# Moving two shifts of a projection stage to GpSimd, and finishing the last pair of tiles among the next sequence's first tiles

**Trace summary.** One profiled execution on the slowest core, in us unless ns is written; L12 is line 12 of the kernel. 1 busy time (PEld: TensorE's weight loads), 2 busy tenths in 40 slices (PEclk: granted clock), 3 DMA queues, 4 the chain that ended last, 5 costly groups with the idle time before them and its releaser, 6 DMA issues. The chain is left out here.

```text
span 2602.2 us, 46157 instructions; the slowest of 8 cores (2587.8 to 2602.2 us)
## 1 busy us (share of the span) xinstructions
PE 2296.7 (88%) x14634; PEld 1033.9 (40%) x14634; DVE 1846.1 (71%) x2547; ACT 1768.4 (68%) x1828; POOL 617.0 (24%) x554
## 2 busy tenths in 40 slices
PE   5989997888786989999979899999988778999997
PEld 2434443333233434444434344444432344444443
DVE  5568786778678687888757455555545869887884
ACT  2289997889846666555321899999996668556541
POOL 1100002333356011434541000000002610233345
PEclk9999998999987999999989999999999989999999
DMA  8634433445434311222264100000011431112112
GB/s 172 122 114 132 146 129 128 146 139 175 174 134 138 114 49 57 74 81 78 79 171 97 39 18 18 18 18 15 17 50 62 162 130 57 57 65 73 70 69 81
DMA packets 78691, 238.82 MB, mean 92 GB/s; under 512 B 8064, under 2 KB 20480, under 8 KB 78208
## 3 DMA queue, kind: packets, MB, share of 16 engines
q0 software_dynamic: 43776, 126.36, 16.1%
q1 hardware_dynamic: 34688, 109.51, 13.1%
HBM read 210.94 MB, written 42.21 MB: 97 GB/s over the span
## 5 line engine op out<-in xcount | busy, mean ns | idle before, releaser
L801 ACT ACTIVATE s_pt<-psc,s_bnd 128x1024 bf16<-128x1024 f32 x1024 | 1055.7, 1129 | 113.7 <-PE psc L477 108.2
L500 PE MATMUL psa<-s_pt,s_vsb 64*128 64x512 bf16 x4056 | 668.0, 382 | 60.1 <-DVE s_ivfm L700 51.5
L1226 PE MATMUL psc<-s_w2q,s_gact 128*128 128x512 fp8e4 x2048 | 454.3, 382 | 0.0
L477 PE MATMUL psc<-s_qk 64*128 64x512 bf16 x2048 | 409.3, 382 | 28.6 <-ACT s_pt L801 18.5
L1505 ACT ACTIVATE s_gact<-s_hb,cb_sb,cw_sb 128x512 bf16<-128x512 bf16 x256 | 187.5, 802 | 277.2 <-DVE s_hb L1295 277.2
L414 PE MATMUL psb<-s_xn,s_xqfm 64*128 64x512 bf16 x1752 | 351.0, 382 | 24.8 <-DVE s_bnd L664 24.7
L500 PEld LDWEIGHTS psa<-s_pt,s_vsb 64*128 64x128 bf16 x4056 | 188.5, 94 | 338.9 <-issue 309.0
L1551 POOL CAST s_gact<-s_yi 128x1024 bf16<-128x1024 int16 x128 | 182.5, 1452 | 587.9 <-DVE s_yi L1359 587.9
L1226 PEld LDWEIGHTS psc<-s_w2q,s_gact 128*128 128x128 bf16 x2048 | 201.8, 99 | 244.4 <-issue 6.3
L1191 PE MATMUL psa<-s_xqfm,s_w1g 128*128 128x512 bf16 x1024 | 243.4, 390 | 18.2 <-DVE s_sgb L1351 8.8
L627 DVE RECIPROCAL s_ivfm<-s_ivfm 128x512 f32<-128x512 f32 x64 | 214.1, 3346 | 33.2 <-DMA s_ivfm<-sums 33.0
(11 more groups left out here) (136 smaller groups left out, 2742.9 us busy)
## 6 DMA issues: line engine op xcount, KB each, us to landing
s_wst<-w_t POOLq DMA_DIRECT2D x64, 1024.0 KB, 7.3
s_w1g<-w1q SPq DMA_DIRECT2D x64, 512.0 KB, 3.2
s_wst<-x SPq DMA_DIRECT2D x32, 512.0 KB, 5.4
s_ivfm<-sums SPq DMA_DIRECT2D x128, 128.0 KB, 3.1
s_xb<-x SPq DMA_DIRECT2D x32, 512.0 KB, 4.3
x2scr<-s_xb SPq DMA_DIRECT2D x32, 512.0 KB, 2.7
s_x2b<-x2scr POOLq DMA_DIRECT2D x16, 1024.0 KB, 5.3
out<-s_x2b POOLq DMA_DIRECT2D x32, 512.0 KB, 3.8
```

Source lines behind the costliest of these rows:

```text
L477: ins = t_.matmul(scp[t % 2][:, h * 512:(h + 1) * 512], kbuf(p)[r, kt * 128:kt * 128 + 128], qbuf(p)[r, qb * 512:qb * 512 + 512], start=Tr ...
L500: ins = t_.matmul(acc[:, h * 512:(h + 1) * 512], v_weights(t, h, rows), exps(t)[rows, h * 512:(h + 1) * 512], start=(kt == 0 and r == 0), ...
L801: a.activation(exps(t), scp[t % 2][:], AF.Exp, bias=small(p, 13)).then_inc(ex)
L1226: ins = t.matmul(fps[:, f0:f0 + 512], gact[:, g0:g0 + 128], w2q[:, c * D + nb * 512:c * D + (nb + 1) * 512], start=(c == 0), stop=(c == HC ...
```

**Old kernel.**

| what | value |
|---|---|
| time, median of 3 runs | 2601.75 us (2600.53 to 2682.12) |
| the profiled execution: its own time / its span | 2603.74 us / 2602.2 us |
| spans of the cores | 2587.8 to 2602.2 us |
| granted TensorE clock, mean of each core | 0.960 to 0.967 |
| PE busy | 2296.7 us (88%) |
| DVE busy | 1846.1 us (71%) |
| ACT busy | 1768.4 us (68%) |
| POOL (GpSimd) busy | 617.0 us (24%) |

**Reference program.**

```python
# x: (16, 2048, 1024)
def attn(x):                       # 16 heads of 64
    q, k, v = heads(x, wq, bq), heads(x, wk, bk), heads(x, wv, bv)
    att = softmax(q @ k.T / 8) @ v
    return merge(att) @ wo.T + bo

def act_quant(x):
    scale = 127.0 / clip(max(abs(x), axis=-1), 1e-05)
    return clip(round(x * scale), -128, 127) / scale

def ffn(x):                        # w1: 4096x1024, w2: 1024x4096, both made ternary
    h = act_quant(x) @ ternary(w1).T
    h = silu(depthwise_conv1d(h, conv_w, conv_b))      # 3 taps over time
    return act_quant(h) @ ternary(w2).T

x = x + layernorm(attn(layernorm(x)))
x = x + layernorm(ffn(layernorm(x)))
```

**Patch.** In the projection stage both shifts (minus mean times inverse deviation, one number per row) are computed on GpSimd right behind the power they need; the residuals of the last two tiles and the casts of the last three go to DVE. In the first sequence's network the residual of one pair is placed behind a cast on GpSimd. The last pair of that network is finished (statistics, power, affine, norm, residual, store) in between the next sequence's tiles 4 to 8, and the early statistics, powers and offsets of the next sequence's four first tiles come one or two steps later. The second sequence's network has no successor and keeps its own ending.

```diff
@@ _attention: gpsimd
-        powers(g, EARLY, NT)
+        if s:
+            powers(g, EARLY, EARLY + 3)
+            last_power()
+            powers(g, EARLY + 3, EARLY + 4)
+            last_tile(0)
+            powers(g, EARLY + 4, EARLY + 5)
+            last_tile(1)
+            powers(g, EARLY + 5, NT)
+        else:
+            powers(g, 0, NT)
@@ _attention: vector, in the loop over tiles
+            if s and i == 4:
+                last_stats()
+            if s and i == 5:
+                last_affine()
@@ _attention: scalar
-        normed(a, EARLY, NT)
+        if s:
+            normed(a, EARLY, EARLY + 3)
+            last_norm()
+            normed(a, EARLY + 3, NT)
+        else:
+            normed(a, 0, NT)
@@ _projection: vector
+        def residual(k):
+            v.wait_ge(y1, k + 1)
+            v.wait_ge(x_in[k % 4], 16 * (k // 4 + 1))
+            v.tensor_tensor(xbuf(k), xbuf(k), half(yq, k), ALU.add).then_inc(x2d)
+
+        def cast(k):
+            v.wait_ge(rnd, k + 1)
+            v.wait_ge(tr, k - 1)
+            v.wait_ge(cst, k)
+            v.tensor_copy(half(xqt, k), half(qi, k)).then_inc(cst)
...
-            if 2 <= i <= NT + 1:
-                k = i - 2
-                v.wait_ge(pwb, k + 1)
-                v.scalar_tensor_tensor(col(k, 36), col(k, 32), -1.0, col(k, 35),
-                                       ALU.mult, ALU.mult).then_inc(shb)
             if 3 <= i <= NT + 2:
                 bound(i - 3)
-            if i < NT:
-                v.wait_ge(pwa, i + 1)
-                v.scalar_tensor_tensor(col(i, 16), col(i, 12), -1.0, col(i, 15),
-                                       ALU.mult, ALU.mult).then_inc(sha)
+            if NT - 3 <= i - 4 < NT:
+                cast(i - 4)
             if i == 0:
                 before.last_outputs(v)
             if 1 <= i <= NT:
-                v.wait_ge(x2d, i)
+                v.wait_ge(x2d, min(i, NT - 2))
+                if i - 1 >= NT - 2:
+                    residual(i - 1)
+                    v.wait_ge(x2d, i)
                 stats(xbuf(i - 1), i - 1, 20, stb)
@@ _projection: gpsimd
-        for i in range(NT + 4):
-            if 1 <= i <= NT:
+        for i in range(NT + 1):
+            if 1 <= i <= NT - 2:
                 k = i - 1
                 g.wait_ge(y1, k + 1)
                 g.wait_ge(x_in[k % 4], 16 * (k // 4 + 1))
@@
                 g.tensor_tensor(col(i, 15), col(i, 14), sb["nhalf"][:, 0:1],
                                 ALU.pow).then_inc(pwa)
-            if i >= 4:
+                g.wait_ge(pwa, i + 1)
+                g.tensor_scalar(col(i, 16), col(i, 12), col(i, 15), -1.0,
+                                ALU.mult, ALU.mult).then_inc(sha)
+            if 4 <= i < NT + 1:
@@
                 g.tensor_tensor(col(k, 35), col(k, 34), sb["nhalf"][:, 0:1],
                                 ALU.pow).then_inc(pwb)
+                g.wait_ge(pwb, k + 1)
+                g.tensor_scalar(col(k, 36), col(k, 32), col(k, 35), -1.0,
+                                ALU.mult, ALU.mult).then_inc(shb)
@@ _p5_ffn: vector
-                if P >= 16 and P % 4 == 0 and P != NP and (P - 16) // 4 < (NQ if after else NQ - 1):
+                if P >= 16 and P % 4 == 0 and P != NP and (P - 16) // 4 < NQ - 1:
                     affine((P - 16) // 4)
...
-                if P >= NP and P % 4 == 3 and (P - 15) // 4 < (NQ if after else NQ - 1):
+                if P >= NP and P % 4 == 3 and (P - 15) // 4 < NQ - 1:
                     stats((P - 15) // 4)
...
-                if after and P == NP + 6:
+                if after and P == NP + 8:
                     for i in range(after.early):
                         after.stats(v, i)
-                if after and P == NP + 8:
+                if after and P == NP + 9:
                     for i in range(after.early):
                         after.offset(v, i)
             if after:
-                after.vector(v)
+                after.vector(v, lambda: stats(NQ - 1), lambda: affine(NQ - 1))
                 middle.vector(v)
@@ _p5_ffn: scalar
-                if P >= 16 and P % 4 == 0:
+                if P >= 16 and P % 4 == 0 and not (after and P == NP + LAG + 1):
                     norm((P - 16) // 4)
...
-                after.scalar(a)
+                after.scalar(a, lambda: norm(NQ - 1))
@@ _p5_ffn: gpsimd
+            def last_tile(j):
+                add_tile(NQ - 1, j)
+                store(NQ - 1, j)
...
-                if P > NP and P % 4 == 1 and (after or P < NP + LAG + 2):
+                if NP + 1 < P < NP + LAG + 2 and P % 4 == 1:
                     residual((P - 17) // 4)
                 for W in rounded_at(P):
                     cast(W)
...
-                if 17 <= P < NP and P % 4 == 1:
+                if 17 <= P <= NP + 1 and P % 4 == 1:
                     residual((P - 17) // 4)
...
-                if after and P == NP + 7:
+                if after and P == NP + 9:
                     after.powers(g, 0, after.early)
             if after:
-                after.gpsimd(g, out_st)
+                after.gpsimd(g, out_st, lambda: rsqrt(NQ - 1), last_tile)
```

More of the change, by code:

```diff
@@ L308, in powers, with gpsimd @@
                             ALU.pow).then_inc(pw)
-    def gpsimd(g, out_stored=None):
+    def gpsimd(g, out_stored=None, last_power=None, last_tile=None):
         def load_w(k):
@@ L640, in last_outputs, with vector @@
         scale(v, 31)
-    def vector(v):
+    def vector(v, last_stats=None, last_affine=None):
         def qk_evac(n):
@@ L790, in normed, with scalar @@
                          scale=lncol(i, 15)).then_inc(xnd)
-    def scalar(a):
-        normed(a, EARLY, NT)
+    def scalar(a, last_norm=None):
+        if s:
[4 more added lines that the diff above has]
+            normed(a, 0, NT)
         for t in range(T):
@@ L1571, in last_rsqrt, with add_tile, store @@
                                 ALU.pow).then_inc(pw)
+            def add_tile(q, j):
+                g.wait_ge(x2_in, 16 * (q + 1))
+                g.wait_ge(idn, 2 * q + j + 1)
+                g.tensor_tensor(x2b[:, j * D:(j + 1) * D], x2b[:, j * D:(j + 1) * D],
+                                fsb[:, j * D:(j + 1) * D], ALU.add).then_inc(fin)
+            def store(q, j):
+                g.wait_ge(fin, 2 * q + j + 1)
+                g.dma_start(rows(dr["out"], q, j), x2b[:, j * D:(j + 1) * D]).then_inc(out_st, 16)
             def residual(q):
-                g.wait_ge(x2_in, 16 * (q + 1))
                 for j in range(2):
[L1576 to L1581, removed]
+                    add_tile(q, j)
                 for j in range(2):
-                    g.wait_ge(fin, 2 * q + j + 1)
-                    g.dma_start(rows(dr["out"], q, j), x2b[:, j * D:(j + 1) * D]).then_inc(out_st, 16)
+                    store(q, j)
+            def last_tile(j):
+                add_tile(NQ - 1, j)
+                store(NQ - 1, j)
             for P in range(NP + LAG + 3):
-                if P > NP and P % 4 == 1 and (after or P < NP + LAG + 2):
+                if NP + 1 < P < NP + LAG + 2 and P % 4 == 1:
                     residual((P - 17) // 4)
@@ L1592, in _ @@
                     load_x2((P - 14) // 4)
-                if P >= 15 and P % 4 == 3 and (P - 15) // 4 < (NQ if after else NQ - 1):
+                if P >= 15 and P % 4 == 3 and (P - 15) // 4 < NQ - 1:
                     rsqrt((P - 15) // 4)
-                if 17 <= P < NP and P % 4 == 1:
+                if 17 <= P <= NP + 1 and P % 4 == 1:
                     residual((P - 17) // 4)
@@ L1599, in _ @@
                     last_rsqrt(1)
-                    store(NQ - 1)
+                    store(NQ - 1, 0)
+                    store(NQ - 1, 1)
                 if after and P == NP + 4:
```

**After the run.** Faster: a run takes 1.6% less time than it did.

The kernel after takes 2562.85 us (median) against 2601.57 us before, a ratio of 0.9844 with a 95% interval of 0.9825 to 0.9863: about 40 us, or 1.6%, faster.

The account below looks back on a forecast made before the run. The prediction took VectorE to bound the kernel in the projection stage, with GpSimd the limit after the change. Two stages gave 32 us, the sequence change 3 us, the residual nothing: 35 us, so 2567 us, between 2547 and 2592 us.

Parts of the forecast that it names:

- VectorE bounds the stage, and its multiply is held by GpSimd's add.: Projection stage: VectorE takes 6.96 us a tile, 1.22 us of it a 128x1 multiply held off by GpSimd's 2.35 us add.
- A tile gains about 1.0 us, 12 us per stage.: Projection stage: with both shifts off VectorE a tile gains about 1.0 us, over some 13 tiles 12 us per stage.
- GpSimd becomes the limit at 5.7 to 5.9 us a tile.: Projection stage: GpSimd's 4.5 us tile plus two shifts, estimated at 0.55 us each, and waits becomes the limit.
- The forecast way to the slower side: Projection stage: shifts cost GpSimd 1.04 us each, its tile grows to about 7.2 us, the kernel ends near 2609 us.
- 4 us of tail per stage: Projection stage's end: last two adds and last casts on VectorE, no held-off shifts, save 4 us that TensorE waits for.
- The last pair among the next tiles: 3 us.: Start of the second sequence: finishing the last pair among the first tiles gains 3 us net.
- The two terms: Start of the second sequence: TensorE's 10.20 us idle time goes, but the pair's work delays first tiles by 6 to 7 us.
- The residual behind a cast frees nothing that TensorE waits for.: Network: placing GpSimd's residual of one pair behind a cast frees nothing TensorE waits for, so no gain.
- The sum, 35 us: Whole kernel: 32 us from two projection stages and 3 us from the change of sequence.

**Why the prediction was right, and what it missed.**

The kernel became 1.6% faster, 2562.85 us, where 2567 us was forecast with a range of 2547 to 2592 us. **The main cause: in the projection stage a tiny VectorE operation on two tensors (scalar_tensor_tensor, 128x1) stood still whenever GpSimd's 2.35 us residual add was running, and VectorE was what set the stage's pace.** Writing that operation with one tensor and a per-row scalar, still on VectorE, took its median from 1208 to 214 ns and the kernel from 2601 to 2579 us, 22 us. Moving it to GpSimd, as the change does, with the last tiles' adds and casts on VectorE, gave 33 us by itself (ratio 0.9872, 0.9845 to 0.9899), of which 29.6 us (mean of the cores) stand in the stage, against 22.2 us for the other form alone. How the 7.4 us between the two divide between the shifts off VectorE and the moved adds and casts was not tried.

That the add held the multiply can be seen on all cores of the kernel before: of the 256 multiplies that follow the second statistics, 227 began while an add was running, and all of these but one ended 12 to 20 ns after the add did. It was not the add alone: 16 more, two on each core, began 0.15 us into GpSimd's 1.04 us cast, took 0.90 us and ended 10 to 14 ns after the cast. The other 13 had neither beside them and took 159 or 160 ns.

The Trainium skill says of this, in SBUF — State Buffer, section "Who interferes with whom", that a VectorE instruction with two SBUF inputs contends with a GpSimd instruction that reads SBUF, and that one with at most one SBUF input outside the two-port modes does not. The trace agrees on both: up to 2252 ns for the first form, 213 to 216 ns for the second, beside the same add.

Step by step:

- *VectorE bounds the stage, and its multiply is held by GpSimd's add.* Right. The multiply ended at the moment when the add ended; changing the form alone removed the wait.
- *A tile gains about 1.0 us, 12 us per stage.* Right in size: the stretch of projection matmuls became 11.4 us shorter per stage (mean of the cores). Part of it is luck: the 6.96 us from which the forecast started is one of the longer tiles, the mean was 6.65 us; the mean after, 5.58 us, is about as much below the forecast's 5.7 to 5.9 us.
- *GpSimd becomes the limit at 5.7 to 5.9 us a tile.* Wrong in detail. The shift cost GpSimd 0.265 us, not the 0.55 us taken over from the power, and a wait of 0.17 us. One tile read in the second stage took 5.42 us; VectorE has no idle time in it that the timeline marks, and GpSimd has half a microsecond. The forecast way to the slower side, 1.04 us for each shift, was four times too dear.
- *4 us of tail per stage, from the last two adds and the last casts on VectorE and from shifts that are no longer held.* Right in size: 3.9 and 3.0 us from the last projection matmul to the network's first. The reason is only in part shown: with the shifts' form changed alone and no add or cast moved, the same stretch became 3.6 and 4.7 us shorter. The adds on VectorE took 1.42 us instead of the 1.24 us read from the kernel's end, against 2.35 us on GpSimd.
- *The last pair among the next tiles: 3 us.* Right in sum, by luck in its terms: with this part changed alone the kernel took 4 us less (ratio 0.9985, 0.9974 to 0.9995). The two terms were both too big by a few us, and the errors took each other away: TensorE's gap shrank by 7.7 us, not 10.20 us, because ScalarE's copies now end it, and the new work among the first tiles cost 2.6 us, not 6 to 7 us.
- *The residual behind a cast frees nothing that TensorE waits for.* Wrong, and the one real miss: with this order changed alone, in both networks, the ratio was 0.9959 (0.9942 to 0.9976), and the ends of the two networks became 8.0 us shorter. The step that failed put this term at nothing and gave no row for it. In the kernel before, two folds of VectorE at that place (the larger of two halves of a tensor, so each on two tensors) took 2.65 and 2.57 us beside GpSimd's adds instead of 0.69 us; TensorE waited 3.32 us for them and then ran 16 matmuls in 6.10 us instead of 3.62 us. It is the same cause as in the projection stage, which the prediction named there and not here.

The sum, 35 us against some 40 us measured, came out near partly by luck: the missed 8 us were offset in part. The projection gave 29.7 us instead of 32, and the slowest core, which sets the time, gained 39.5 us where the mean core gained 45.5 us in the two profiled executions; in the other executions on record this difference is about 3 us and not 6.

The low clock behind TensorE's wait for the two folds can be read from the granted clock of the kernel before in the 8 us from 1265 us (columns: stretch, its length, busy us of PE, weight load, DVE, ACT and POOL, then PEclk as a share of full speed, DMA share, GB/s):

```profile
1265.00:1273.00 8.00, 7.75 (x29) 4.07 (x30) 4.14 (x8) 0.00 (x0) 3.41 (x3) 0.62 0.33 131
```

Ahead of it TensorE had been idle for 3.32 us, and the granted clock is 0.62 of 2.4 GHz on the mean, so mostly at 1.2 GHz. In the kernel after, without that idle time, the same 16 matmuls took 3.62 us and the granted clock is 1.00 in the 8 us from 1243.2 us.

**What to carry to other kernels.**

When a small operation has a spread of durations, as 159 to 2252 ns here, compare its end with the ends of the other engine's long operations: a held operation shows as a long one, not as idle time. Before moving it to another engine, try another form of it in place, which here gave three quarters of the stage's gain (22.2 of 29.7 us) at no cost to GpSimd. And once one pair of operations is seen to hold each other, search the whole trace for the same pair, also where the engine that loses the time is not the busy one, and search the kernel after as well: a move that frees one operation can put another one beside the same add, as the next section shows.

**What the runs showed of the hardware.**

- A shift of 128x1 on GpSimd (tensor_scalar) took 0.265 us, half the time of a power of the same size (0.55 us).
- The one-tensor form is not always free of the wait. In the kernel after, GpSimd's adds now run beside a small chain of VectorE, and a tensor_scalar on 128x4 there took up to 2403 ns where it takes 223 ns otherwise, while on 128x1 it was never held in the runs here (216 ns at most):

```profile
L1300 DVE TENSOR_SCALAR s_kc<-s_m,iwcol_sb x8: 221/223/2403, 925.0 to 2483.0; 128x4 f32<-128x4 f32 x8
L1303 DVE TENSOR_TENSOR s_kc<-s_kc x8: 161/164/2191, 925.3 to 2485.5; 128x4 f32<-128x4 f32 x8
```

  That the width of 4 is what makes the difference was not tried by itself.
- This hold has a price in the kernel after. The scales that TensorE needs next are computed ahead of these two, but VectorE's copy of TensorE's result stands behind them in its list:

```profile
1247.37 2.40 DVE L1300 TENSOR_SCALAR s_kc<-s_m,iwcol_sb 128x4 f32<-128x4 f32 x1
1247.40 4.64 POOL L1608 TENSOR_TENSOR s_x2b<-s_x2b,s_fsb 128x1024 f32<-128x1024 f32 x2
...
1247.80 1.05 PE L1240 MATMUL psa<-eye_sb,s_m 128*128 128x128 f32 x8
...
1249.87 2.19 DVE L1303 TENSOR_TENSOR s_kc<-s_kc 128x4 f32<-128x4 f32 x1
1251.99 0.68 DVE L1383 COPY s_sgb<-psa 128x512 f32<-128x512 f32 x1
...
1252.84 2.36 DVE L1391 TENSOR_TENSOR s_yi<-s_gact,s_sgb 128x1024 int16<-128x1024 bf16 x2 [0.17 <-DVE s_sgb L1383]
1254.20 2.88 POOL L1583 CAST s_gact<-s_yi 128x1024 bf16<-128x1024 int16 x2 [1.06 <-DVE s_yi L1391]
...
1257.33 4.91 PE L1258 MATMUL psc<-s_w2q,s_gact 128*128 128x512 fp8e4 x22 [1.57 <-POOL s_gact L1583]
```

  The matmuls end at 1248.85 us, the copy starts 3.1 us later when the two held operations are through, GpSimd stands idle for 1.06 us until it can cast, and TensorE waits 1.57 us for that cast. So the change leaves some of the hold's cost at the end of each network; what it is worth was read from this chain and not tried by a run.
- The holding goes both ways: in the kernel before two GpSimd adds in a row, each begun while a VectorE operation on two tensors was running, took 5.87 us, where they take 4.64 us with the residual behind the cast.
